# First 512 tokens of the second layernorm: work shared by two engines each for normalising and for leaving PSUM

**Trace summary.** How to read it: one execution, slowest core, us unless ns; L and a number is a source line. 1 busy time by engine, 2 the same in 40 slices (tenths; PEclk the granted TensorE clock), 3 DMA queues, 4 the chain that set the end, 5 groups by cost and what they waited for, 6 DMA issues and landing times.

```text
span 857.8 us, 21148 instructions; the slowest of 8 cores (846.2 to 857.8 us)
## 1 busy us (share of the span) xinstructions
PE 805.3 (94%) x9296; PEld 413.1 (48%) x9296; DVE 336.2 (39%) x621; ACT 325.3 (38%) x420; POOL 155.1 (18%) x245
## 2 busy tenths in 40 slices
PE   2999989989899998996999999999999999999998
PEld 1445445655455554664444444444444444444443
DVE  4660344454444643654653105530046410244200
ACT  3563579979799997894010000100000100000000
POOL 0133000445455552002140000400002100000000
PEclk9999999999999998996999999999999999999999
DMA  8999941488857673017644012441123411044010
GB/s 267 298 146 117 118 68 28 46 92 81 93 72 84 79 112 56 3 52 242 250 147 147 37 44 86 147 142 73 37 74 147 147 74 37 37 148 147 14 49 37
DMA packets 32987, 87.44 MB, mean 102 GB/s; under 512 B 6400, under 2 KB 15616, under 8 KB 27904
## 3 DMA queue, kind: packets, MB, share of 16 engines
q0 software_dynamic: 20224, 24.21, 24.2%
q1 hardware_dynamic: 12672, 61.89, 20.8%
HBM read 101.35 MB, written 25.17 MB: 147 GB/s over the span
## 4 chain that ended last, share of the span: by engine, by line
PE 89%; ACT 3%; issue 3%; DVE 2%; DMA 1%; DVEq 0%; SPq 0%; ACTq 0%
PE arena L639 26%; PE arena L663 26%; PE arena L456 11%; PE arena L539 9%; PE arena L513 7%; PE arena L412 5%; ACT p_sb L744 2%; PE arena L433 2%; PE arenab L390 2%; PE arena L560 1%; DMA x_sb<-x 1%; DVE obf_sb L815 1%; ACT lnf_sb L685 1%; PE arena L489 1%; DVE lntm_sb L770 0%
## 5 line engine op out<-in xcount | busy, mean ns | idle before, releaser
L744 ACT ACTIVATE p_sb<-arena 128x1024 bf16<-128x1024 f32 (+1 forms) x320 | 261.3, 913 | 33.2 <-PE arena L513 27.4
L639 PE MATMUL arena<-lnf_sb,wstage 128*128 128x512 bf16 x1024 | 225.5, 381 | 2.2 <-ACT lnf_sb L685 1.3
L639 PEld LDWEIGHTS arena<-lnf_sb,wstage 128*128 128x128 bf16 x1024 | 99.9, 98 | 121.7 <-issue 3.8
L456 PE MATMUL arena<-lnf_sb,wstage 64*128 64x512 bf16 x896 | 137.2, 385 | 2.5 <-issue 2.5
L896 DVE TENSOR_SCALAR h_sb<-arena,b1c_sb 128x512 bf16<-128x512 f32 x128 | 95.5, 746 | 107.2 <-PE arena L639 106.4
L539 PE MATMUL arena<-v_all,p_sb 64*128 64x65 bf16 x4352 | 113.9, 192 | 12.2 <-issue 9.5
L513 PE MATMUL arena<-qpair,kpair 64*128 64x512 bf16 (+3 forms) x640 | 114.4, 354 | 4.8 <-ACT p_sb L744 4.1
L663 PE MATMUL arena<-lnf_sb,h_sb 128*128 128x512 bf16 x512 | 115.7, 379 | 0.0
L663 PE MATMUL arena<-w2hi_sb,h_sb 128*128 128x512 bf16 x512 | 115.7, 379 | 0.0
L539 PEld LDWEIGHTS arena<-v_all,p_sb 64*128 64x128 bf16 x4352 | 91.4, 95 | 48.8 <-PE arena L539 17.6
L910 DVE TENSOR_TENSOR x_sb<-arena,x_sb 128x512 f32<-128x512 f32 x32 | 22.1, 692 | 198.6 <-PE arena L663 198.6
(11 more groups left out here) (49 smaller groups left out, 401.1 us busy)
## 6 DMA issues: line engine op xcount, KB each, us to landing
wstage<-w1b SPq DMA_DIRECT2D x32, 1024.0 KB, 4.8
x_sb<-x SPq DMA_DIRECT2D x16, 512.0 KB, 19.9
w2b<-w POOLq DMA_DIRECT2D x128, 64.0 KB, 2.8
y<-x_sb SPq DMA_DIRECT2D x32, 256.0 KB, 2.0
w1b<-w POOLq DMA_DIRECT2D x16, 256.0 KB
w1b<-w POOLq DMA_DIRECT2D x64, 64.0 KB
lnf_sb<-w2b SPq DMA_DIRECT2D x2, 2048.0 KB, 13.8
w2hi_sb<-w2b SPq DMA_DIRECT2D x2, 2048.0 KB, 22.2
```

Source lines behind the costliest of these rows:

```text
L456: mm = e.matmul(bankap(6 + isk), AP(wstage, r * 8192 + ((pair - 1) % 4) * 2048 + dc * 256 + isk * 128, [[8 * 1024, 64], [1, 128]]), lnf_sb ...
L639: mm = e.matmul(bankap(ww % 4, TF), AP(wstage, 4 * ((n // 4) % 2) * 1024 + dc * 512 + (ww % 4) * 128, [[8 * 1024, 128], [1, 128]]), lnf2_s ...
L744: at(e.activation(AP(p_sb, (n % NP) * 1024, [[NP * 1024, 128], [512, 2], [1, w]]), AP(arena, 2 * (n % 2) * 512 + off, [[AR, 128], [512, 2] ...
```

**Starting point.**

| what | value |
|---|---|
| device time, median of 3 runs | 858.05 us (856.31 to 859.24) |
| span of the profiled execution, slowest core | 857.8 us |
| spans of the eight cores in it | 846.2 to 857.8 us |
| busy share of the span: TensorE, VectorE, ScalarE, GpSimd | 94%, 39%, 38%, 18% |

**Computes.**

```python
x = L0_attn_x                                   # (8, 2048, 1024) f32
x = x + attention(layernorm(x))                 # 16 heads of 64, causal; then W_out
x = x + relu(layernorm(x) @ w1 + b1) @ w2 + b2  # w1: 1024 x 4096, w2: 4096 x 1024

def layernorm(x, eps=1e-5):
    m = mean(x, axis=-1); v = var(x, axis=-1)
    return (x - m) / sqrt(v + eps)
```

**Change tried.** VectorE does the last `o_add`, the rest of the statistics and `bn_aggr` for tiles 0 and 1, then for tiles 2 and 3; ScalarE makes `rstd` in two halves. VectorE normalises tiles 0 and 2, GpSimd tiles 1 and 3. After the transposes ScalarE copies tiles 0 and 2 out of PSUM, VectorE tiles 1 and 3 (`first_evict`). GpSimd starts on its tiles after VectorE's last statistics (`dve_x4`). The `o_add` of the other twelve tiles moves behind the first copy on VectorE. The later groups are as before, with the semaphore counts shifted.

```diff
--- before.py
+++ after.py
@@ -238,6 +238,7 @@
         dve_ln, dve_q, dve_w = sem("dve_ln"), sem("dve_q"), sem("dve_w")
         dve_k, dve_o, dve_t = sem("dve_k"), sem("dve_o"), sem("dve_t")
         dve_v, dve_p = sem("dve_v"), sem("dve_p")
+        dve_x4, dve_lnf, pool_ln = sem("dve_x4"), sem("dve_lnf"), sem("pool_ln")
         dve_h1, dve_y = sem("dve_h1"), sem("dve_y")
 
         pool_b2, pool_ones = sem("pool_b2"), sem("pool_ones")
@@ -369,9 +370,17 @@
                     cast(i)
                 for i in range(*QUARTERS.get(n, (0, 0))):
                     cast_quarter(i)
+            e.wait_ge(dve_x4, 1)
+            for k in range(2):
+                t = 2 * k + 1
+                at(e.tensor_scalar(
+                    lntm_sb[:, t, :], x_sb[:, t, :],
+                    bag_sb[:, t, 0:1], rsd_sb[:, t, 1:2],
+                    op0=ALU.subtract, op1=ALU.mult), act_rstd, 9 + k).then_inc(pool_ln)
+            e.wait_ge(pool_ln, 2)
             e.wait_ge(b2_in, 16)
             for c in range(TC):
-                e.wait_ge(dve_ln, TC + 4 * (c // 4) + 4)
+                e.wait_ge(dve_ln, TC + 4 * (c // 4) + 2)
                 e.tensor_add(x_sb[:, c, :], x_sb[:, c, :], b2_sb[:, :]).then_inc(pool_b2)
             e.wait_ge(cst_in, 16)
             e.wait_ge(mask_in, 16)
@@ -627,10 +636,15 @@
 
 
             for t in range(4):
-                e.wait_ge(dve_ln, TC + t + 1)
+                if t % 2:
+                    e.wait_ge(pool_ln, t // 2 + 1)
+                else:
+                    e.wait_ge(dve_ln, TC + t // 2 + 1)
                 transposes(t, (6, 7, 2, 3)[t])
             for g in range(NG):
-                e.wait_ge(act_lnf, TC + 4 * g + 4)
+                e.wait_ge(act_lnf, TC + 4 * g + 2)
+                if g == 0:
+                    e.wait_ge(dve_lnf, 2)
                 for ww in range(NWW):
                     n = NWW * g + ww
                     if ww % 4 == 0:
@@ -649,9 +663,9 @@
                         t = (ww - 16) // 2
                         if g == 0 and t == 0:
                             e.wait_ge(dve_t, 4 * NPAIR)
-                        e.wait_ge(dve_ln, TC + 4 * (g + 1) + t + 1)
+                        e.wait_ge(dve_ln, TC + 4 * (g + 1) + t - 1)
                         if t >= 2:
-                            e.wait_ge(act_lnf, TC + 4 * (g + 1) + t - 1)
+                            e.wait_ge(act_lnf, TC + 4 * (g + 1) + t - 3)
                         transposes(t, 4 + t % 2)
                 for i in range(8 * g, 8 * g + 8):
                     c2, dh = (i // 2) % 4, i % 2
@@ -747,8 +761,12 @@
                     AF.Exp, scale=0.125), pe_s, n + 1).then_inc(act_p)
 
             for g in range(NG):
-                rstd(8 + g, 4 * (g % 2), 4, TC + 4 * g + 4)
-                for t in range(4):
+                if g == 0:
+                    rstd(8, 0, 2, TC + 2)
+                    rstd(9, 2, 2, TC + 4)
+                else:
+                    rstd(9 + g, 4 * (g % 2), 4, TC + 4 * g + 4)
+                for t in range(0, 4, 2 if g == 0 else 1):
                     lnf_evict(
                         TC + 4 * g + t, lnf2_sb[:, g % 2, :, t * 128:t * 128 + 128],
                         (6, 7, 2, 3)[t] if g == 0 else 4 + t % 2)
@@ -831,6 +849,13 @@
 
                 lo, hi = ((0, 512), (512, 896), (896, D))[part]
                 e.bn_stats(bst0_sb[:, t, 6 * part:6 * part + 6], x_sb[:, t, lo:hi])
+
+            def first_evict(t):
+
+                at(e.tensor_copy(
+                    lnf2_sb[:, 0, :, t * 128:t * 128 + 128],
+                    AP(arenab, (6, 7, 2, 3)[t] * 1024, [[2 * AR, 128], [128, 8], [1, 128]]),
+                ), pe_tp, TC + t + 1).then_inc(dve_lnf)
 
             e.memset(ones_sb[:, :], 1.0).then_inc(dve_init)
             e.memset(cst_sb[:, 0:1], EPS).then_inc(dve_init)
@@ -879,16 +904,20 @@
 
 
 
-            o_add(4 * NPAIR - 1, 0, 4)
-            e.drain()
-            for t in range(4):
+            for t in (0, 2):
+                o_add(4 * NPAIR - 1, t, 2)
+                e.drain()
                 stats0(t, 2)
-            e.drain()
-            for t in range(4):
+                stats0(t + 1, 2)
+                e.drain()
                 e.bn_aggr(bag_sb[:, t, :], bst0_sb[:, t, :]).then_inc(dve_st)
+                e.bn_aggr(bag_sb[:, t + 1, :], bst0_sb[:, t + 1, :]).then_inc(dve_st)
+            e.drain().then_inc(dve_x4)
+            normalize(8, 0, 0, 0, TC)
+            normalize(9, 2, 2, 2, TC)
+            first_evict(1)
             o_add(4 * NPAIR - 1, 4, TC - 4).then_inc(dve_t)
-            for t in range(4):
-                normalize(8, t, t, t, TC)
+            first_evict(3)
             e.wait_ge(b1_in, 16)
             for g in range(NG):
                 i0 = 4 * ((g + 1) % 2)
@@ -902,7 +931,7 @@
                             stats(4 * (g + 1) + t, i0 + t)
                         if ww in (11, 12, 13, 14):
                             t = ww - 11
-                            normalize(9 + g, 4 * (g + 1) + t, i0 + t, t, TC + 4 * g + 4)
+                            normalize(10 + g, 4 * (g + 1) + t, i0 + t, t, TC + 4 * g + 4)
                 for i in range(8 * g, 8 * g + 8):
                     c, dh = i // 2, i % 2
                     if dh == 0:
```

**Estimate beforehand.** Only the 8.5 us serial stretch before the first FFN matmul could count, with TensorE bounding everything behind it. A 0.15 us earlier start, eaten by a dearer last copy, summed to nearly nothing: 858.3 us, range 856.2 to 860.6.

**After the run.** About level: a run takes 0.43% more time than it did.

The changed kernel takes 859.47 us (median of 20 runs, 857.38 at the least), the kernel before, run beside it, 856.43 us. The ratio is 1.0043, with a 95% interval of 1.0029 to 1.0056: slower by about 3.7 us (0.0043 x 856.43). Disturbed executions are left out of the ratio but not of the medians.

What follows compares the result with a forecast made beforehand.

Steps and rivals of the forecast that it cites:

- GpSimd's price: GpSimd normalising its two tiles: estimated at 1.5 us each, the second needed ready near 401.8 us.
- the upper bound: GpSimd at 2.3 us a tile, as for two-operand additions: tile 3 ready at 403.05, stretch ending about 1.3 us later.
- The sum: Last addition to first FFN matmul: earlier start, dearer last copy, together 0.1 us better if GpSimd is in time.
- One operand of 1024 columns: GpSimd's normalise: one operand estimated at 1.5 us a tile, two-operand additions of this size at 2.3 us.
- The strongest way to slower: GpSimd at 3 us or more per tile, TensorE starving between transposes, first FFN matmuls at half clock: 861.5 us.
- everything behind the stretch stays as it is: From the first FFN matmul at 404.42 us on: bound by TensorE and unchanged.
- the stretch: Serial part from the last epilogue addition at 395.92 us to the first FFN matmul at 404.42: 8.5 us of 857.8.
- The start of the first normalise: Tile 0 on VectorE, 2.47 us after the last addition before the change: perhaps 0.15 us earlier with pairs.
- VectorE's copies out of PSUM: Copy after the last transpose: 1.2 us on VectorE, against about 0.95 us on ScalarE.

**Why the prediction held in its range and failed in its verdict.**

The main cause of the loss of about 3.7 us is that normalising a tile of 128x1024 takes GpSimd 3.77 to 4.31 us and VectorE mostly 0.81, and GpSimd's two tiles stand one behind the other (8.09 us) ahead of the last transposes. From the last epilogue addition to the first FFN matmul a core takes 12.79 us instead of 8.57 (means of the eight cores). With VectorE normalising all four tiles and the rest of the change kept it took 8.24 us, with a ratio to the kernel before of 1.0013 (0.9996 to 1.0031); with GpSimd's two tiles put alone into the kernel before it took 13.19 us, with a ratio of 1.0053 (1.0033 to 1.0073).

- **The verdict.** The forecast was no change, 858.3 us in a range of 856.2 to 860.6, with a chance of 0.18 for slower by over 0.3%. The time, 859.47 us, lies in the range, but the ratio of 1.0043 (1.0029 to 1.0056) is most likely a loss over 0.3%. That the range held was luck. The forecast stood on 858.05 us for the kernel before, the median of three runs; beside the changed kernel it took 856.43, the median of twenty. A loss of 0.43% on 858.05 would have been 861.7 us, outside the range.
- **The step that failed: GpSimd's price.** GpSimd was to normalise its second tile just in time for the transposes, which would then run on without a gap. Its price was taken as 1.5 us a tile, with 2.3 us as the upper bound, from GpSimd's additions of two tensors. Those are another operation, and no bound for this one: a tile took 3.77 us with VectorE mostly idle and 4.31 beside VectorE's two tiles. The sum asked for the second tile 5.9 us after the last addition (401.8 - 395.92); it came after 10.57 (402.54 - 391.97), and TensorE stood idle 2.47 and 1.91 us between the transposes.
- **One operand of 1024 columns was thought cheaper than two.** The shape of the data said so, the operation did not: for 512 columns a copy took 0.60 us, a subtraction of a per-row scalar 1.55, the subtraction and a multiplication by another 2.07. The Trainium skill, GPSIMD Engine Reference, section "Engine selection", puts operations with one input at roughly line rate on GpSimd; the copy here may be near that, the two per-row operations are not, and the measurement decides.
- **The strongest way to slower was the right one.** It named GpSimd at 3 us or more a tile, TensorE starving between transposes, the first FFN matmuls at half clock, and 861.5 us, which is 3.45 over its base of 858.05. All three occurred, and the loss was 3.7 us. From the first FFN matmul to the eighth result the mean core took 16.62 us instead of 15.55: before, four cores of eight found the full clock, after none. With VectorE normalising all four tiles, and the transposes unbroken again, three of eight found it; in the three other kernels in which the last transposes wait for GpSimd none of 24 did.
- **That everything behind the stretch stays as it is was wrong.** In the profile before, seven of the eight cores wait for the third block of w1, weights that are requested when the first four FFN results are done, five of them 1.5 to 3.3 us; the mean over eight is 1.61 us. After, none waits: the load of w2 ahead of that block is then through (on core 0 it ended 6.2 us behind the block's request before, 2.9 us ahead of it after). So 4.22 us in the stretch and 1.07 at the clock became 3.18 at the end, with 0.50 from the rest behind. With one tile on GpSimd the stretch was 0.95 us longer than with none and the way to the end only 0.14, the wait falling from 1.51 to 0.17 us.
- **The sum had the wrong sign.** Its terms were a start 0.15 us earlier and a last copy of 1.2 us on VectorE in place of 0.95 on ScalarE, which make 0.1 us worse, and it was written down as 0.1 us better. Either is far below the loss. The upper bound that it gave for GpSimd's second tile (403.05) is 402.98 by its own numbers, 398.35 + 2 x 2.31.
- **The start of the first normalise** was to be 0.15 us earlier. It was not: 2.49 us after the addition (394.46 - 391.97) against 2.47 before. With pairs the first 1/sqrt(v + eps) is there at 393.76, but VectorE comes to its first tile only after the second pair's statistics.
- **VectorE's copies out of PSUM** were priced at 1.2 us by a multiplication of f32 operands; the bf16 copy took 0.69, less than ScalarE's 1.02. With VectorE normalising all four tiles the stretch was 0.33 us shorter than before in the mean (8.24 against 8.57), but from the first FFN matmul to the eighth result these cores took 0.32 us longer (15.87 against 15.55), three of them instead of four finding the full clock. The way from the addition to the end stayed the same (462.11 against 462.15), so nothing measurable came of it.

What stays open: what the pairs and the shared copies alone are worth; the interval of 0.9996 to 1.0031 allows anything from 0.04% faster to 0.31% slower, so that a part of the 3.7 us may be theirs. Delaying the FFN's start, or loading the third w1 block earlier, was not tried by itself; that the wait absorbs part of a delay rests on one profile each of five kernels.

**What to carry to other kernels.**

Before work on a serial path is handed to a second engine, price it there by the same operation with the same kinds of operands, not by one that moves as many bytes: here the ratio between the engines was about five to one, and an in-order consumer waits for the slowest producer. Look also at which weight load the next stage waits for, because a part of a delay ahead of it may be given back there (here 1.61 us of the 5.3 lost). And compare from an event that every core has, such as the last epilogue addition, where the spans of single executions scatter by more than the effect.

**What the runs showed of the hardware that was not expected.**

- VectorE and GpSimd slowed each other, but neither held the other up to its end. Beside VectorE's two tiles GpSimd's tile took 4.31 us instead of 3.77; VectorE's two took 2.25 us together, one of them 1.345 us instead of 0.81. With GpSimd kept back until VectorE was done the two took 1.72 us. The Trainium skill, SBUF — State Buffer, section "Who interferes with whom", states an exclusive lock on a pair of ports that the two engines share, for VectorE instructions in a two-port mode, which by its words `tensor_scalar` can enter: the one that comes second blocks until the first is through. The trace agrees that the two get in each other's way, here by about 0.53 us on either side, but VectorE ended both its tiles while GpSimd's first was still running.
- A copy of 128x1024 bf16 out of PSUM took VectorE 0.69 us, while a multiplication of as many f32 elements out of PSUM took 1.23.
- TensorE's granted clock was at its half level (1.2 of 2.4 GHz) behind the gap of the last epilogue. It came back during the first FFN matmuls on all cores of the kernel after and on four of the kernel before; on the other four of the kernel before it came back towards the end of the unbroken run of transposes or within 0.6 us behind it, and there it stayed at the full level through the idle 1.3 to 1.7 us between the transposes and the first FFN weight load. Before, the first eight results took 14.5 to 14.8 us on those four cores and 16.3 to 16.6 on the others.
